# Stacked high and low keys for the values' product, the result added in the ring, and two VectorE steps at other places

**Profiler page.** One profiled execution on the slowest core, in us unless ns is written; L12 is line 12 of the kernel. 1 busy time (PEld: TensorE's weight loads), 2 busy tenths in 40 slices (PEclk: granted clock), 3 DMA queues, 4 the chain that ended last, 5 costly groups with the idle time before them and its releaser, 6 DMA issues.

```text
span 1042.1 us, 25159 instructions
## 1 busy us (share of the span) xinstructions
PE 996.6 (96%) x9625; PEld 672.0 (64%) x9679; DVE 886.3 (85%) x2068; ACT 562.3 (54%) x852; POOL 666.8 (64%) x784
## 2 busy tenths in 40 slices
PE   7888999999999999999999999999999999999875
PEld 6745666666666666666666666666666666666643
DVE  5888887788888988898888988898888988889795
ACT  3644445555655555555555556555555556555444
POOL 3145554557767777777767777777767766565555
PEclk9999999999999999999999999999999999999989
DMA  9425344433334332433334342533333342332201
GB/s 349 142 72 119 54 65 65 65 65 54 70 69 70 72 79 60 80 70 69 70 70 70 72 79 59 81 70 70 70 70 72 64 64 48 49 57 56 43 6 36
DMA packets 221942, 77.19 MB, mean 74 GB/s; under 512 B 202928, under 2 KB 218880, under 8 KB 221312
## 3 DMA queue, kind: packets, MB, share of 16 engines
q1 hardware_dynamic: 221664, 75.54, 35.8%
q10 hardware_dynamic: 160, 0.04, 0.0%
HBM read 22.06 MB, written 4.19 MB: 25 GB/s over the span
## 4 chain that ended last, share of the span: by engine, by line
PE 82%; DVE 6%; issue 2%; POOL 2%; ACT 1%; DMA 0%; POOLq 0%; DVEq 0%; SPq 0%
PE bank L988 29%; PE bank L1039 14%; PE bank L1074 14%; PE bank L1025 8%; PE bank L1057 8%; PE bank L1098 2%; PE bank L1170 2%; PE bank L1160 2%; PE bank L1141 0%; PE bank L1300 0%; PE bank L1259 0%; POOL scores L1633 0%; DVE a_l L2033 0%; PE bank L1245 0%; DVE q_l L1988 0%
## 5 line engine op out<-in xcount | busy, mean ns | idle before, releaser
L1393 ACT ACTIVATE q_h<-bank,vecs 128x512 f16<-128x512 f32 x128 | 87.9, 687 | 198.4 <-PE bank L988 198.3
L2033 DVE SCALAR_TENSOR_TENSOR a_l<-bank,vecs,a_h 128x512 f16<-128x512 f32 x124 | 92.8, 748 | 73.6 <-ACT a_h L1427 73.5
L1074 PE MATMUL bank<-wo_h,a_h 128*128 128x256 f16 x480 | 130.8, 273 | 1.3 <-issue 1.1
L1074 PE MATMUL bank<-wo_h,a_l 128*128 128x256 f16 x480 | 130.8, 273 | 0.0
L1074 PE MATMUL bank<-wo_l,a_h 128*128 128x256 f16 x480 | 130.8, 273 | 0.0
L1633 POOL TENSOR_TENSOR scores<-scores,row_max 128x512 f32<-128x512 f32 x63 | 65.7, 1042 | 92.8 <-DVE row_max L2010 92.8
L1644 POOL TENSOR_TENSOR scores<-scores,row_inv 128x512 f32<-128x512 f32 x63 | 65.7, 1042 | 70.7 <-DVE row_inv L2039 70.6
L1415 ACT ACTIVATE k_h<-bank,vecs 128x512 f16<-128x512 f32 x128 | 87.5, 684 | 38.0 <-PE bank L988 38.0
L2016 DVE SCALAR_TENSOR_TENSOR k_l<-bank,vecs,k_h 128x512 f16<-128x512 f32 x128 | 95.3, 744 | 14.0 <-ACT k_h L1415 13.9
L1057 PE MATMUL bank<-p_T,v_h 128*128 128x128 f16 x1024 | 99.3, 219 | 5.3 <-issue 5.3
L1025 PE MATMUL bank<-k_h,q_h 128*128 128x64 f16 x1024 | 103.0, 193 | 0.5 <-issue 0.4
(11 more groups left out here) (381 smaller groups left out, 3164.2 us busy)
## 6 DMA issues: line engine op xcount, KB each, us to landing
x_ring<-in_x_dram SPq DMA_DIRECT2D x32, 128.0 KB, 2.6
inputs<-in_ctx_dram SPq DMA_DIRECT2D x30, 128.0 KB, 2.2
out_dram<-y_out SPq DMA_DIRECT2D x27, 128.0 KB, 1.7
raw_k<-in_L_xattn_ki_w_dram SPq DMA_DIRECT2D x4, 512.0 KB, 5.7
raw_q<-in_L_xattn_q_w_dram SPq DMA_DIRECT2D x4, 512.0 KB, 10.8
raw_v<-in_L_xattn_vi_w_dram SPq DMA_DIRECT2D x1, 2048.0 KB, 18.3
factors<-f_block SPq DMA_DIRECT2D x112, 16.0 KB, 1.8
x_ring<-in_L_xattn_nq_s_dram SPq DMA_DIRECT2D x1, 1024.0 KB, 10.3
```

The source lines that it names most:

```text
L1074: mm = pe.matmul(bank_o[:, 0:DIM], a[:, quad % 2, h, s * P:(s + 1) * P], w[:, head * DIM:(head + 1) * DIM], start=h == 0 and i == 0, stop= ...
L1393: act.activation(q_h[:, j % 2, :, half], product_bank(j, "q")[:].rearrange("p (b t) -> p b t", t=SEQ), ACT.Identity, bias=vecs[:, j:j + 1] ...
L2033: dve.scalar_tensor_tensor(a_l[:, (u - 1) % 2, s, :], product_bank(j, "a")[:], value_bias(j), a_h[:, (u - 1) % 2, s, :], ALU.add, ALU.subt ...
```

**Starting point.**

| What | Value |
|---|---|
| time, median of 3 runs | 1046.13 us (1046.02 to 1049.2) |
| profiled execution: its own time, its span | 1044.31 us, 1042.1 us |
| busy: TensorE, its weight loads | 996.6 us (96%), 672.0 us (64%) |
| busy: VectorE, ScalarE, GpSimd | 886.3 us (85%), 562.3 us (54%), 666.8 us (64%) |
| granted clock of TensorE, mean | 0.993 |
| chain of waits that ended last | TensorE 82%, VectorE 6%, issue 2%, GpSimd 2%, ScalarE 1% |
| queue 1 of the DMA | 75.54 MB, 35.8% of 16 engines' span |

**Computes.**

```python
def _L0_xattn_ref(x, context, ...):
    q = rms_norm(x @ q_w + q_b, nq_s).reshape(B, S, H, D)
    k_img = rms_norm(img_ctx @ ki_w + ki_b, nki_s).reshape(B, -1, H, D)
    v_img = (img_ctx @ vi_w + vi_b).reshape(B, -1, H, D)
    out_img = sdpa(q, k_img, v_img)            # softmax(q k^T / sqrt(128)) v, per sequence
    ...
    return out @ o_w + o_b

def _L0_ffn_ref(inputs, ln_w, ln_b, W1, b1, W2, b2):
    x = bf16_round(inputs)
    h = mx_layernorm(x, ln_w, ln_b)
    h = mx_linear(h, W1, b1)                   # mx_quant on both operands, groups of 32
    h = mx_gelu(h)
    h = mx_linear(h, W2, b2)
    return bf16_round(residual + h)

x = x + _L0_xattn_ref(_layernorm(x), ctx_2048, ...)
x = x + _L0_ffn_ref(_layernorm(x), ...)
```

**Modification.**

- Values' high part is no longer multiplied with both parts of the probabilities while its low part is multiplied with the high one. For each sequence, `v_both` has 64 high and 64 low key rows stacked on the 128 partitions, and the probabilities are written twice, side by side, before the transpose. One matmul over all 128 partitions then takes high and low values together, for one sequence (64 columns); two of them, for the high and the low probabilities, make a sequence's product. A head has 16 matmuls of 64 columns where it had 12 of 128 columns. The low times low part is now in the sum.
- To stack them, ScalarE copies the high half of the second sequence to its own place, VectorE writes the low part to a staging place (`v_low`, where `y_out` was), and SyncE moves its halves by DMA across partitions (`move_values`, two transfers for each two blocks).
- The rounded probabilities are written 1,024 wide, by ScalarE and GpSimd, instead of 512 wide with zeros between. Both transposes count on one semaphore.
- The final sum of the feed-forward layer is written into the ring of x, and the store reads the ring. A load into the ring waits for that store; GpSimd no longer waits for the store before.
- On VectorE, the statistics of a new block of x (`ln_block`) move from the end of the third slot of a quad to the middle of the first one, and the rounding of the middle activations (`ff_quantised` with `g_tmp`) from the end of the second slot to the middle of the third one.

```diff
@@ -606,7 +606,8 @@
         k_h, k_l = sb("k_h", [P, TILE], F16), sb("k_l", [P, TILE], F16)
-        v_h, v_l = sb("v_h", [P, 2, BLOCKS, 512], F16), sb("v_l", [P, 2, BLOCKS, 512], F16)
+        v_both = sb("v_both", [P, 2, BLOCKS, 2, 512], F16)
+        v_low = k["y_out"][:].rearrange("p a d -> p (a d)").bitcast(F16).rearrange("p (i n) -> p i n", i=2)
         scores = sb("scores", [P, TILE], F32)
...
@@ -615,7 +616,7 @@
-        p_T = sb("p_T", [P, 2, 2, BLOCKS, 2, P], F16)
+        p_T = sb("p_T", [P, 2, 2, 2 * BLOCKS, P], F16)
         a_h, a_l = sb("a_h", [P, 2, QUAD, TILE], F16), sb("a_l", [P, 2, QUAD, TILE], F16)
...
@@ -751,11 +752,27 @@
-        def by_half(ap):
-            return ap[:].rearrange("p (b c t) -> p b c t", c=4, t=SEQ)[:, :, 0:4:3, :]
-
-        def halves_of(ap):
+        def in_copies(ap):
             return ap[:].rearrange("p (b i t) -> p b i t", i=2, t=SEQ)
+
+        def for_copies(ap):
+            return ap[:].rearrange("p (b t) -> p b t", t=SEQ).unsqueeze(2).to_broadcast([P, 2 * BLOCKS, 2, SEQ])
+
+        def low_stage(turn, u, s):
+
+            if turn.first == 0 and u == 0 and s < 2:
+                return p_T[:, 1, 0, :, :].rearrange("p b t -> p (b t)")[:, s * 512:(s + 1) * 512]
+            return v_low[:, s % 2, :]
+
+        def low_stages(turn, u, pair):
+
+            if turn.first == 0 and u == 0 and pair == 0:
+                return p_T[:, 1, 0, :, :].rearrange("p b t -> p (b t)").rearrange("p (i n) -> p i n", i=2)
+            return v_low[:, :, :]
+
+        def moved_count(n):
+
+            return 32 * (n.value // 2)
...
@@ -888,7 +905,8 @@
                         return
-                    need(sp, y_done, b + -RING, n_blocks)
+                    if (b + -RING).exists(n_blocks):
+                        sp.wait_ge(stored[u % 2], half_count(b + -RING, u % 2))
                     need(sp, ln_step, b + -BLOCKS, n_blocks, LN_STEPS, 1)
...
@@ -906,12 +924,21 @@
                     need(sp, av_mm, pair + -2, n_pairs, 2)
-                    if pair.first == 0:
-                        sp.wait_ge(zeroed, 7)
-                    for part, (half, ready, done) in enumerate(((probs_h, probs_hi, ph_turned), (probs_l, probs_lo, pl_turned))):
+                    if pair.first == 1:
+                        sp.wait_ge(v_moved, 32)
+                    for part, (half, ready) in enumerate(((probs_h, probs_hi), (probs_l, probs_lo))):
                         need(sp, ready, pair, n_pairs)
-                        sp.dma_start_transpose(p_T[:, pair.first % 2, part, :, :, :].rearrange("p b i t -> p (b i) t"),
-                                               half[:]).then_inc(done, 16)
+                        sp.dma_start_transpose(p_T[:, pair.first % 2, part, :, :], half[:]).then_inc(p_turned, 16)
+
+                def move_values(turn, u, pair):
+
+                    n = at_tile(turn, HEADS, QUAD * u + 2 * pair + 1)
+                    sp.wait_ge(v_hi, 2 * (n.value + 1))
+                    sp.wait_ge(v_lo, n.value + 1)
+                    low = low_stages(turn, u, pair)
+                    blocks = slice(2 * pair, 2 * pair + 2)
+                    sp.dma_start(v_both[SEQ:P, u % 2, blocks, 0, :], low[0:SEQ, :, :]).then_inc(v_moved, 16)
+                    sp.dma_start(v_both[0:SEQ, u % 2, blocks, 1, :], low[SEQ:P, :, :]).then_inc(v_moved, 16)
...
@@ -942,6 +969,7 @@
                         turn_probs(at_tile(turn, 8, 2 * u - 1))
+                        move_values(turn, u, 0)
                         if turn.first == 0 and u == 1:
...
@@ -960,16 +988,17 @@
                             turn_probs(at_tile(turn, 8, 2 * u))
-                        b, _, v = block_of(turn, u, -7)
+                        move_values(turn, u, 1)
+                        b, block_turn, v = block_of(turn, u, -7)
                         if b.exists(n_blocks) and b.first != late_z.first:
                             need(sp, y_done, b, n_blocks)
-                            sp.dma_start(out_rows[bass.ds(b.value * P, P), :], y_out[:, v % 2, :]).then_inc(stored[v % 2], 16)
+                            sp.dma_start(out_rows[bass.ds(b.value * P, P), :], ring(block_turn, v)).then_inc(stored[v % 2], 16)
                 turns(sp, body)
                 turn_probs(last_pair)
                 for b in (late_z, late_a, late_b):
                     need(sp, y_done, b, n_blocks)
-                    sp.dma_start(out_rows[b.value * P:(b.value + 1) * P, :], y_out[:, b.value % 2, :]).then_inc(stored[b.value % 2], 16)
+                    sp.dma_start(out_rows[b.value * P:(b.value + 1) * P, :], ring(late_turn, b.value % BLOCKS)).then_inc(stored[b.value % 2], 16)
                 for d in range(BLOCKS + 1):
...
@@ -1045,17 +1074,16 @@
                         return
-                    need(pe, ph_turned, pair, n_pairs, 16)
-                    need(pe, pl_turned, pair, n_pairs, 16)
-                    need(pe, v_lo, quad_end, n_heads)
+                    need(pe, p_turned, pair, n_pairs, 32)
+                    pe.wait_ge(v_moved, moved_count(quad_end + 1))
                     need(pe, o_added, n + -5, n_heads)
                     values(bank_a, u, s)
                 def values(bank_a, u, s):
-                    for b in range(BLOCKS):
-                        for i, (v, p) in enumerate(passes(v_h, v_l, 0, 1)):
-                            mm = pe.matmul(bank_a[:, b * P:(b + 1) * P], v[:, u, b, s * HEAD:(s + 1) * HEAD],
-                                           p_T[:, s // 2, p, b, :, (s % 2) * SEQ:(s % 2 + 1) * SEQ], start=i == 0, stop=i == 2)
+                    for b in range(2 * BLOCKS):
+                        for part in range(2):
+                            mm = pe.matmul(bank_a[:, b * SEQ:(b + 1) * SEQ], v_both[:, u, b // 2, b % 2, s * HEAD:(s + 1) * HEAD],
+                                           p_T[:, s // 2, part, b, (s % 2) * SEQ:(s % 2 + 1) * SEQ], start=part == 0, stop=part == 1)
                     mm.then_inc(av_mm, 1)
...
@@ -1404,11 +1431,11 @@
                             need(act, probs_done, pair, n_pairs)
-                            need(act, ph_turned, pair + -1, n_pairs, 16)
-                            act.activation(by_half(probs_h), halves_of(probs), ACT.Identity).then_inc(probs_hi, 1)
+                            need(act, p_turned, pair + -1, n_pairs, 32)
+                            act.activation(in_copies(probs_h), for_copies(probs), ACT.Identity).then_inc(probs_hi, 1)
                         if n.exists(n_heads):
                             need(act, v_mm, n, n_heads)
-                            act.activation(v_h[:, u % 2, s, :], product_bank(j, "v")[:], ACT.Identity).then_inc(v_hi, 1)
+                            act.activation(v_both[:, u % 2, s, 0, :], product_bank(j, "v")[:], ACT.Identity).then_inc(v_hi, 1)
                             if late_slot(turn, j) == 1:
...
@@ -1426,6 +1453,9 @@
                                            bias=value_bias(j)).then_inc(av_hi, 1)
+                        if n.exists(n_heads):
+                            need(act, v_hi, n, n_heads, 2, 1)
+                            act.activation(v_both[SEQ:P, u % 2, s, 1, :], v_both[SEQ:P, u % 2, s, 0, :], ACT.Identity).then_inc(v_hi, 1)
                         if 0 <= late_slot(turn, j) < QUAD:
...
@@ -1578,10 +1608,8 @@
                         need(pool, out_step, b, n_blocks, OUT_STEPS)
-                        before = b + -2
-                        if before.exists(n_blocks):
-                            pool.wait_ge(stored[u % 2], half_count(before, u % 2))
-                        pool.tensor_tensor(y_out[:, u % 2, :], res[:], ring(block_turn, u), ALU.add).then_inc(y_done, 1)
+                        x_b = ring(block_turn, u)
+                        pool.tensor_tensor(x_b, res[:], x_b, ALU.add).then_inc(y_done, 1)
...
@@ -1655,8 +1683,8 @@
                             need(pool, probs_hi, pair, n_pairs)
-                            need(pool, pl_turned, pair + -1, n_pairs, 16)
-                            pool.tensor_tensor(by_half(probs_l), halves_of(probs), by_half(probs_h), ALU.subtract).then_inc(probs_lo, 1)
+                            need(pool, p_turned, pair + -1, n_pairs, 32)
+                            pool.tensor_tensor(in_copies(probs_l), for_copies(probs), in_copies(probs_h), ALU.subtract).then_inc(probs_lo, 1)
                         b = fresh + -2
...
@@ -1803,6 +1829,13 @@
+                def values_low(turn, n, j):
+                    u, s = j // QUAD, j % QUAD
+                    need(dve, v_hi, n, n_heads, 2, 1)
+                    if s % 2 == 0 and n.value >= 4:
+                        dve.wait_ge(v_moved, moved_count(n))
+                    low(low_stage(turn, u, s), product_bank(j, "v")[:], v_both[:, u % 2, s, 0, :], v_lo)
+
                 def ln_block(b, block_turn, u):
...
@@ -2010,11 +2042,14 @@
                             if late_slot(turn, j) != 2:
-                                need(dve, v_hi, n, n_heads)
```

(31 more changed lines are left out.)

**Estimate beforehand.** TensorE's issue was taken to set the time mid-kernel, with 82% of the chain. Saving 0.20 us in each of 128 heads, 26 us, less 2 us given back, led to 1022 us, range 1016 to 1034.

**After the run.** Change in run time: +0.98%.

The changed kernel takes 1055.94 us (median; 1053.03 to 1057.91) where the kernel before takes 1046.02 us in the same comparison: a ratio of 1.0098, 95% interval 1.0079 to 1.0117. It is slower by 1%, and the forecast was 1022 us.

What follows compares the result with a forecast made beforehand.

Steps and rivals of the forecast that it cites:

- The gain: In values' product on TensorE: 16 matmuls at 29 ns, 0.47 us for 0.67, saves 0.20 us per head, 26 us in all.
- What is added lies beside the path: ScalarE's copy, wider probability roundings and VectorE's moved work were to fit in idle time: 113.6 us ScalarE, 42.8 us VectorE.
- gave back only 2 us: Allowance for some slots and the ends losing a little: 2 us taken off the 26 us gain.
- ScalarE's copy: One copy of half the partitions per head on ScalarE, about 0.6 us, claimed to lie beside the path.
- GpSimd's low rounding: Probabilities written 1,024 columns wide on GpSimd: 1158 ns to about 1913 ns, 0.75 us per pair, beside the path.
- The new link: v_l, ScalarE's copy, DMA of 2 to 3 us, then the quad's first values: ends near 509.5, margin 1 to 2 us.
- The strongest way to the other side: SyncE issues moves late, VectorE waits for staging: 2 us or more in 32 quads, plus ScalarE's delay: 1055 us; slower 0.07.

**Why the prediction was wrong.**

**The cause of the measured time.** The two additions that stack the operands cost 31 us, more than the 20 us that the product gives back. With both left out the kernel took 1024.91 us instead of 1055.94, against 1045.28 for the kernel before. The roundings of the probabilities, written twice as wide, cost 21.5 us (with them 512 wide the changed kernel took 1034.45 us), the transfers of the low values across partitions 11.7 us (without them 1044.2 us). The result added in the ring and VectorE's new order are worth nothing by themselves: alone in the kernel before they gave 1044.77 us. In the profiled executions the two additions cost 10.6 us before head 36, 17.0 in the middle and 5.3 from head 124 on.

**The gain: right.** The product was to fall from 0.67 to 0.47 us a head, by the 29 ns that matmuls of 64 columns take in the scores. It takes 0.47 us, and with both additions left out a middle quad of four heads takes 28.46 us instead of 29.27, four times 0.20. The whole kernel then gains 20.4 us of the 26 forecast: heads 36 to 124 gain 16.9 us of 18, the first 36 heads 4.1 of 7, and the end, where TensorE is busy for only 78% of the time in the kernel before, loses 0.7.

**"What is added lies beside the path": the step that failed.** It rested on idle time summed over 500 us (113.6 us on ScalarE before q_h, 42.8 on VectorE before a_l), and the sum gave back only 2 us for all that is added. Those sums say how long an engine is idle, not where in its order. ScalarE's copy was indeed free: it takes 0.63 us a head, and stands in the kernel of 1024.91 us too. The wider roundings were not. Three things were missed:

- ScalarE rounds the high probabilities in odd slots immediately before the values' high part. The sum had no term for that rounding; it grew from 630 to 1057 ns. With only the low rounding narrow the kernel took 1045.7 us, with both narrow 1034.45, so with the transfers in place this one costs 11 us. VectorE waits for the values' high part, in the kernel after as follows (300 to 800 us: us in total, times, longest):

```profile
DVE y_out L1829 <- ACT v_both L1438: 19.0, 36, 0.7
DVE a_l L2068 <- ACT a_h L1454: 13.3, 32, 0.6
```

  Most of these waits come from VectorE's new order and cost nothing: with that order alone in the kernel before, the first is 16.4 us, the second fell from 42.8 to 17.3, and the time is the same. With the low rounding narrow the first is 21.6 us as long as the high rounding is wide, and 14.5 when it is narrow too: 7 us in 500, or 0.4 us a quad. A quad that waits for no transfer takes 28.81 us in the one and 28.46 in the other.
- GpSimd's low rounding was forecast at 1913 ns, from an instruction with a float32 result; with a float16 result it takes 2131, so it grew by 0.97 us a pair, not 0.75. With only this rounding narrow the kernel took 1045.7 us, 10 of the 21.5 us less.
- That longer GpSimd work runs into one of VectorE's instructions. The timelines of VectorE and GpSimd, first the kernel before, then the kernel after (start us, us, engine, line):

```profile
549.55 1.91 POOL L1663 TENSOR_TENSOR g_tmp<-g_tmp,g_add 128x1024 f32<-128x1024 f32 x1
551.63 0.43 DVE L1826 CUSTOM_DVE_ANT_0 gy<-gy,inputs 128x256 f32<-128x256 f32 x1
```

```profile
495.48 2.13 POOL L1687 TENSOR_TENSOR probs_l<-scores,probs_h 128x1024 f16<-128x1024 f32 x1
497.56 1.91 POOL L1691 TENSOR_TENSOR g_tmp<-g_tmp,g_add 128x1024 f32<-128x1024 f32 x1
498.88 0.88 DVE L1859 CUSTOM_DVE_ANT_0 gy<-gy,inputs 128x256 f32<-128x256 f32 x1
```

  Before, GpSimd's rounding ends at 551.46 and VectorE's sum of squares starts at 551.63. After, the same sum starts at 498.88, while GpSimd works until 499.48, and takes 0.88 us instead of 0.43: it ends 0.28 us behind GpSimd's end. In 15 of 17 quads from 300 to 800 us the first sum of the quad is held up so, always until 0.28 us behind GpSimd's end, and it averages 0.85 us. In every kernel with the narrow low rounding all of them lie between 418 and 428 ns. That is some 0.4 us of VectorE's time a quad. Only a part of it reaches the quad: without a wait for a transfer a quad takes 28.97 us with both roundings wide, and 28.81, not 28.46, with the low one narrow, where no sum is held up. So in such a quad the wide low rounding adds 0.16 us to the 0.35 of the high one. The Trainium skill, page "SBUF — State Buffer", section "SBUF: two separate sides", says that VectorE and GpSimd share a port pair as an exclusive lock, which a VectorE instruction with two SBUF inputs also needs against a GpSimd instruction that reads SBUF, and that the loser blocks for the whole instruction. The trace agrees: gy and inputs are both in SBUF, as is g_tmp, which GpSimd reads, and 0.88 against 0.43 us is the wait for GpSimd's end.

**The new link: named, with too much margin.** Copy, transfer and transpose were expected to end 1 to 2 us ahead of the quad's first values. The forecast took 2 to 3 us for the transfers and let them leave at the low rounding's end; the 1.33 us that it took for a transpose is only the time for which the issue holds SyncE's queue, and from issue to landing a transpose takes 3.2 us in the kernel before. In the kernel after the transfers leave 1.4 and 2.0 us behind the rounding's end (medians of 17 quads), as the low transpose holds the queue for 1.2 us and the first transfer for 0.6, and land after 2.4, in some quads up to 4.0 us, so the first values start 4.5 us behind it in the median. With both roundings narrow half of the quads do have the margin, 0.9 to 1.1 us: the wider roundings used it up. Instead of a margin TensorE has a wait of 0.48 us a quad on average. Yet without the transfers a middle quad is only 0.2 us shorter, since VectorE is then what TensorE waits for, 0.2 to 0.5 us ahead of an output projection.

**The strongest way to the other side: the right link, the wrong weight.** It gave 1055 us by transfers issued late and VectorE waiting for its staging place, 2 us or more in each of 32 quads, plus a delay on ScalarE that it didn't price. The time was met by luck: 32 times 2 us is 64, VectorE waits 1.9 us in 500 for the staging place, and the transfers are the smaller cause. The roundings weren't in it.

**The end.** From head 124 on the kernel after takes 97.7 us instead of 91.7, and 92.4 with both additions left out. The last pair's chain in the kernel after is low rounding, transpose, values:

```profile
991.72 2.13 POOL probs_l L1776
993.87 3.49 DMA p_T<-probs_l
997.40 1.11 PE bank L1085 x32
```

TensorE isn't idle all this time, since it has an output projection left over; its timeline shows 2.19 us of idle time ahead of the values:

```profile
997.40 1.11 PE L1085 MATMUL bank<-p_T,v_both 128*128 128x64 f16 x32 [2.19 <-DMA p_T<-probs_l]
```

The low rounding's width is the smaller part here: with it narrow the end is only 0.7 us shorter, without the transfers 2.6. How the rest comes about isn't shown.

**What stays open.** How the high rounding's half of the 21.5 us divides between VectorE's waits and the later start of everything in GpSimd's and SyncE's order was not separated, and with the low rounding wide alone no kernel was run. Nor was one with the colliding sum of squares moved away from GpSimd's work, so what the collision costs is read from the traces and not tested by itself. Why the low rounding's width costs 6.8 us before head 36 is open too. The clock can have a small part: before head 36 there are two stretches of 3.4 us at a granted 0.50 in the kernel after, and one each in the kernel before and with the low rounding narrow.

**What to carry to other kernels.**

A saving on TensorE makes every neighbour's period shorter too (here a quad was to go from 29.27 to 28.46 us): add up what the other engines do between two of VectorE's pieces, in their order, and not their idle time over the kernel. Work that only prepares a cheaper matmul (a copy made wide, a move across partitions) has to be priced at the place where its result is waited for; here 0.97 us on GpSimd, 0.43 us on ScalarE and two transfers for each pair of heads, for 0.40 us of TensorE's time. Leaving out each addition alone and then both shows what each costs, and that the gain itself was real. And a wait in the profile is no cost yet: VectorE's 16.4 us of new waits came with an unchanged time.

**What the runs showed of the hardware that was not expected.**

- GpSimd's two-input instructions took longer with a float16 result: 1024 columns of float32 took 1913 ns with a float32 result and 2131 ns with a float16 one (which here also reads each column twice), 512 columns 1042 and 1158 ns.
- VectorE's multiply and sum over two SBUF operands took 0.70 to 1.01 us instead of 0.42 where it started well inside a GpSimd instruction of 1.91 us, and ended 0.28 us behind that instruction each time.
- A DMA transpose and plain transfers in SBUF that left within 1 us of it slowed each other: for the low transposes 3.1 us to land became 4.7 in the median, for the transfers 2.4 became 4.3, once the transfers were issued from another engine. The Trainium skill, page "DMA: Bandwidth & Descriptors", section "Rules for kernel authors", says that spreading transfers over issuing engines gives no bandwidth, since all run on the same 16 DMA engines, and saves sequencer time only. The trace agrees: issued from ScalarE the transfers left 1.3 us earlier and took 1.9 us longer to land, and the kernel took 1068.32 us.
